# Degree counts in the second conv pass of a four-layer graph network: 39 source blocks on DVE as a bf16 add of halves and a reduce, 10 on ACT

### Which function is being tuned?

```python
x = _layernorm(x + _L0_gnn_ref(...))   # two graph convs: relu(segment_sum(x[src], dst) @ W_rel + b + x @ W_root)
x = _layernorm(x + _L1_gnn_ref(...))   # two weighted means over the edges, each with a small dense part
x = _layernorm(x + _L2_gnn_ref(...))   # by source: needs deg and dinv
x = _layernorm(x + _L3_gnn_ref(...))   # an edge network, summed by target
```

```python
deg = jax.ops.segment_sum(jnp.ones(row.shape, embed.dtype), row, num_segments=n)     # row is src
dinv = jnp.where(deg > 0, jax.lax.rsqrt(jnp.maximum(deg, 1.0)), 0.0)
```

### What does the change do?

`ACT_FROM` goes from 29 to 39: ACT counts 10 blocks of each line instead of 20. DVE counts 39, in two instructions instead of one: it adds the first 64 and the last 64 targets of each block, bf16 to bf16, into a new area `halves` (39 x 64 columns), and reduces that. The new area is cut out of the same tile `stream`, just ahead of the smaller `junk` areas, and the wait of the next pass's loads covers it. The values are small whole numbers.

```diff
-ACT_FROM = 29
-JUNK = (BLOCKS - ACT_FROM) * P
-assert 2 * WIDE_SLOTS * WIDE >= STREAMS * LINE + 2 * JUNK and PIECE_SLOTS == 2 * WIDE_SLOTS
+ACT_FROM = 39
+JUNK, HALVES = (BLOCKS - ACT_FROM) * P, ACT_FROM * (P // 2)
+assert 2 * WIDE_SLOTS * WIDE >= STREAMS * LINE + 2 * JUNK + HALVES and PIECE_SLOTS == 2 * WIDE_SLOTS
...
+        halves = stream[:, :].bitcast(BF16)[:, 2 * WIDE_SLOTS * WIDE - 2 * JUNK - HALVES:2 * WIDE_SLOTS * WIDE - 2 * JUNK]\
+            .rearrange("p (b d) -> p b d", d=P // 2)
...
-                    if 2 * (slot + 1) * WIDE > 2 * WIDE_SLOTS * WIDE - 2 * JUNK:
+                    if 2 * (slot + 1) * WIDE > 2 * WIDE_SLOTS * WIDE - 2 * JUNK - HALVES:
                         sp.wait_ge(deg_read, BLOCKS)
...
             def count_degrees(n):
                 dve.wait_ge(streamed[n % STREAMS], 16 * (n // STREAMS + 1))
-                node(v.tensor_reduce(deg_b[:, n % 2, 0:ACT_FROM],
-                                     counts_of(n % STREAMS)[:, 0:ACT_FROM * P].rearrange("p (b d) -> p b d", d=P),
-                                     AX.X, ALU.add))
+                of = counts_of(n % STREAMS)[:, 0:ACT_FROM * P].rearrange("p (b two d) -> p b two d", two=2, d=P // 2)
+                node(v.tensor_tensor(halves, of[:, :, 0, :], of[:, :, 1, :], ALU.add))
+                node(v.tensor_reduce(deg_b[:, n % 2, 0:ACT_FROM], halves, AX.X, ALU.add))
                 dve.wait_ge(deg_summed, n + 1)
```

### Where does the old version spend its time?

The page is one execution under the profiler, slowest core; times in us unless marked ns, Lnnn a source line. Parts: engine busy times, 40 slices in busy tenths (PEclk is TensorE's granted clock), DMA queues, the critical chain, the costliest instruction groups (busy, mean ns, idle before and its releaser), DMA issues.

```text
span 4313.4 us, 90312 instructions
## 1 busy us (share of the span) xinstructions
PE 3622.9 (84%) x36043; PEld 2714.0 (63%) x36044; DVE 2969.4 (69%) x5334; ACT 1680.0 (39%) x5041; POOL 1864.6 (43%) x1803
## 2 busy tenths in 40 slices
PE   7888888898887778888477786798889999999997
PEld 6888888888876653333222332598666666666665
DVE  8999999999877752444444444244667767777676
ACT  4888888888878840000000000000222222222222
POOL 1000000000000001577777777700777777777775
PEclk9999999999989989998688887799999999999998
DMA  3777777777866679999699999796444444444444
GB/s 145 290 288 293 296 277 293 280 294 288 314 213 228 225 252 380 334 287 288 157 260 260 285 257 294 180 390 233 116 118 121 118 120 119 122 117 120 116 124 93
DMA packets 431793, 969.03 MB, mean 225 GB/s; under 512 B 80335, under 2 KB 356585, under 8 KB 406025
## 3 DMA queue, kind: packets, MB, share of 16 engines
q1 hardware_dynamic: 371497, 899.18, 61.7%
q0 software_dynamic: 59872, 64.00, 7.9%
HBM read 641.05 MB, written 321.95 MB: 223 GB/s over the span
## 4 chain that ended last, share of the span: by engine, by line
POOL 29%; DVE 27%; PE 22%; issue 11%; ACT 8%; DMA 3%; POOLq 0%; DVEq 0%; ACTq 0%; SPq 0%
POOL recs_d L1955 16%; POOL e_rows L1979 13%; DVE tab L635 10%; ACT stream L2011 6%; DVE hot_s L632 5%; PE acc L2613 4%; DVE tab L630 4%; PE acc L2674 3%; PE acc L2685 2%; PE acc L2642 2%; PE acc L2580 2%; PE acc L2649 1%; PE acc L991 1%; PE acc L2660 1%; DMA stream<-w_d 1%
## 5 line engine op out<-in xcount | busy, mean ns | idle before, releaser
L1979 POOL DMA_INDIRECT e_rows<-parts_d,e_gidx x980 | 963.1, 983 | 505.0 <-issue 294.1
L1955 POOL DMA_INDIRECT recs_d<-recs,places_i x735 | 798.6, 1087 | 223.9 <-issue 223.9
L2580 PE MATMUL acc<-stream,tab 128*64 128x512 f32 (+1 forms) x2548 | 666.6, 619 | 59.0 <-DMA stream<-w_d 57.5
L889 PE MATMUL acc<-tab,hot_s 128*128 128x196 bf16 x3136 | 619.8, 249 | 68.2 <-DVE tab L635 31.5
L891 PE MATMUL acc<-tab,hot_s 128*128 128x98 bf16 x3136 | 585.4, 210 | 5.4 <-issue 5.4
L892 PE MATMUL acc<-tab,hot_s 128*128 128x98 bf16 x3136 | 584.3, 210 | 2.3 <-issue 2.3
L635 DVE TENSOR_TENSOR tab<-tab,weights 128x2352 bf16<-128x2352 bf16 x392 | 540.3, 1378 | 0.0
L784 ACT CAST a_line<-acc 128x392 bf16<-128x392 f32 x784 | 472.1, 602 | 125.7 <-PE acc L892 109.8
L2580 PEld LDWEIGHTS acc<-stream,tab 128*64 128x64 f32 x2548 | 203.1, 148 | 445.6 <-issue 378.0
L557 POOL DMA_INDIRECT fetch<-edges_in,row_of x50 | 67.0, 1341 | 956.7 <-DVE row_of L571 948.8
L784 ACT COPY w_half<-acc 128x392 f32<-128x392 f32 x784 | 474.8, 606 | 0.0
(11 more groups left out here) (284 smaller groups left out, 6797.5 us busy)
## 6 DMA issues: line engine op xcount, KB each, us to landing
stream<-w_d SPq DMA_DIRECT2D x168, 1792.0 KB, 21.1
w_d<-w_half SPq DMA_DIRECT2D x98, 1568.0 KB, 9.4
a_d<-a_line SPq DMA_DIRECT2D x49, 1568.0 KB, 5.8
stream<-a_d SPq DMA_DIRECT2D x49, 1568.0 KB, 6.8
stream<-at_d SPq DMA_DIRECT2D x84, 896.0 KB, 16.5
e_lowT<-recs_d SPq DMA_DIRECT2D x126, 448.0 KB
at_d<-at_runs SPq DMA_DIRECT2D x49, 896.0 KB, 4.1
at_d<-at_runs SPq DMA_DIRECT2D x49, 640.0 KB
```

What stands on the lines that cost most here:

```text
L889: mm(to, s, cols[:, 0:2, :].rearrange("p a n -> p (a n)"), start=k % 2 == 0, stop=True, skip_group_check=True)
L1955: pool.indirect_dma_start(recs_d, bass.IndirectOffsetOnAxis(places_i[:, i % 2, t:t + 1], 0), recs[:, i * TPB + t, :], None, bounds_check=S ...
L1979: pool.indirect_dma_start(e_rows[:, i % GRING, t, :], None, parts_d, bass.IndirectOffsetOnAxis(e_gidx[:, i * EG + t:i * EG + t + 1], 0)).t ...
L2580: last = mm(to[s % 2 * D:(s % 2 + 1) * D], table[:, s, :], wide_pieces[:, i % WIDE_SLOTS, 0:cols, :, d * P // 2:(d + 1) * P // 2], start=s ...
```

### How fast was the old version?

| what | value |
|---|---|
| median of 3 runs | 4312.65 us (4310.07 to 4320.18) |
| the profiled execution | 4315.21 us |
| its span, first to last instruction | 4313.4 us |
| mean granted TensorE clock | 0.921 of full speed |
| busy: PE, DVE, POOL, ACT | 3622.9, 2969.4, 1864.6, 1680.0 us |
| the `CONV2` pass, first reduce to last `take` | 1225.2 to 1566.1 us |

### Did it help?

Run time went down by 0.76%.

| | median | lowest to highest | ratio to before, 95% interval |
|---|---|---|---|
| before, 7 runs | 4315.77 us | 4306.95 to 4332.06 | |
| with the change, 7 runs | 4282.86 us | 4267.58 to 4298.86 | 0.9924 [0.9897, 0.995] |

The change makes the kernel faster by 33 us, 22 to 45 by the interval. The forecast was 4282, on the ground of 30.6 us. The profiled execution took 4267.58 us, 47.6 less than the one before; so one profile against another shows more than the medians do, and the stages have to be taken apart.

The account below looks back on a forecast made before the run. ACT's counts were taken to pace plain lines at 5.84 us, DVE and PE following. Gains of 0.2 + 6 x (1.06 + 4.0) = 30.6 us gave a median of 4282, range 4270 to 4292.

Parts of the forecast that it names:

- plain line: Line of the pass without norms or turning of nodes: DVE sets 4.80 us, in place of ACT's 5.84.
- first group: First six lines from 1232.54: 28.92 us against 29.16, 0.2 us gained, as DVE seldom waited there.
- part B: Last five lines of a group, before the norms: 24.12 us in place of 28.12, 4.0 us gained.
- line 7k + 1: Group's second line, with take and table copy: 6.09 us in place of 7.15, 1.06 us gained.
- first stretch of part A: Group's start to its next line's count, with PE's turn of the nodes: stays 9.31 us, set by PE.
- far bounds: Limits for the add's time: 0.92 us at one-source bf16 speed, 2.75 us at f32 speed.
- pattern group: Group from 1369.21 to 1413.79, 44.58 us, taken as the model for all six like groups.
- The rule against it: Skill page: a flush of about its own length less 266 ns follows each DVE operation, so the add costs far more.
- part A shrinks more: Rival: PE's turn and 14 matmuls run quicker, 1.5 us less per group, 40 us gained, 4273; chance 0.10.
- part A doesn't shrink: Rival: slow matmuls make DVE wait for the dense part, part A stays 16.46 us, 24 us gained, 4288; chance 0.10.
- The loads: SP's line loads land after 6.8 us, inside the 9.6 us until PE may want them: hidden, no cost.
- Nothing lost behind: Stages after the pass: all start earlier by what the pass loses, with nothing counted lost.

Follow-up runs that it names:

- e2: Changed kernel with ACT_FROM back at 29: DVE adds halves and reduces 29 blocks, ACT still counts 20; pass 341.0 us, against 340.9 before and 303.4 with the change.
- e1: Changed kernel without the add of halves: DVE counts 39 blocks with one reduce, ACT 10; pass 348.3 us, against 340.9 before and 303.4 with the change.
- e3: Changed kernel with the add of halves done twice into the same place; pass 372.0 us, against 303.4 with the change.
- e4: Changed kernel with six unused ACTIVATEs more on ACT after its counts of lines 7, 14 and 21; pass 306.6 us, against 303.4 with the change.
- e5: Changed kernel with ACT_FROM at 35, so DVE counts 35 blocks and ACT 14; median 4267.01 us, ratio to before 0.9875, pass 291.5 us.
- e6: Changed kernel with ACT_FROM at 37 and the halves folded once more before the reduce; median 4260.06 us, ratio to before 0.9862, pass 279.4 us.

### Why was the prediction right?

The time, 4282.86, is 0.9 us from the forecast, and the main part of its mechanism is the one forecast: plain lines at DVE's pace of 4.8 us. That the two agree so closely is partly luck: the runs scatter by some 30 us, and the pass gave 6.9 us more than I had worked out, 6.0 of them from a stretch that I had put at nothing. By the steps of the sum, each against the timelines (before, and after):

| step | forecast | measured |
|---|---|---|
| add of halves, 2496 columns | 1.45 us | 1.449 us |
| reduce, 2496 columns | 2.75 us | 2.753 us |
| plain line | 4.80 us | 4.79 us |
| first group, gain | 0.2 us | 36.49 - 36.25 = 0.24 us |
| five lines of part B, six groups, gain | 24.0 us | 168.26 - 144.49 = 23.77 us |
| line 7k + 1 with its table, six groups, gain | 6.4 us | 43.33 - 35.89 = 7.44 us |
| first stretch of part A, six groups, gain | 0 | 56.96 - 50.93 = 6.03 us |
| sum | 30.6 us | 37.48 us |

- **The price of the add.** The nearest rows, two bf16 TENSOR_TENSORs of other shapes, gave it to 4 ns (1453 against 1449). Neither of the far bounds was near. That the operands are runs of 64 columns with gaps of 64 made no difference.
- **The handover.** ACT leaves the path and DVE takes it; e2 and e1 show that neither part of the change does that alone, and e3 that each microsecond of DVE in a plain line is then a microsecond of the pass.
- **Line 7k + 1.** The 1.56 us for the take and the table copy stands in no row and is 0.1 too much: in the rows before they fill the time from 1384.20 to 1385.67, 1.47 us, and with the change from 1369.28 to 1370.74, 1.46. That is 0.6 us of the 1.0 that this step gave beyond the forecast; the rest is that the pattern group's line of 7.15 was shorter than the mean of the six, 7.22.
- **The rule against it.** The flush that the Trainium skill, page "VectorE: DVE Perf Modes", section "The DRAIN you can't avoid", puts behind each DVE operation cost nothing that the trace shows: the reduce starts 1.48 us after an add of 1.45 (1375.53 to 1377.01), and in e3 a second add as close behind the first. The trace disagrees with such a gap behind the end of an operation, 1.18 us behind an add of 1.45; whether the 1.45 us hold a flush within them, no row here tells.
- **The step that failed.** "The first 9.31 us stay, as PE sets them" was wrong. Two things meet at the product: PE's own way to it, and ACT's copy, which before the change starts 4.80 to 4.81 us after the start of every group. The 0.6 us that I read as ACT's slack were that copy, 0.58 us long. In three of the six groups PE stood 0.73 to 0.95 us for it, and ACT set the product at 5.42 us; the first line below is one of them. In two others TensorE's clock was 0.50, its 1.2 GHz level, from the turn to the product, as the second line shows, and PE itself came at 5.60, as in e3. In the pattern group both were there at 5.42 us: the copy had ended 0.03 us before, and PE's 14 matmuls, 2.1 us long at a mean clock of 0.56, took 2.08 at the same clock in the third of the six groups with the change, where ACT is early. So the group that I chose as the pattern was one in which PE hardly waits.

```profile
1273.10 1.07 PE L1001 MATMUL acc<-xT,mats 64*64 64x512 f32 x2 [0.73 <-ACT xT L1046]
```

```profile
1419.85:1425.38 5.53, 5.53 (x29) 4.79 (x29) 4.50 (x3) 5.53 (x36) 0.00 (x0) 0.50 0.00 0
```

With the change the copy starts at 1.89 us, PE's own way takes 4.54 to 4.62, and the stretch 8.45 to 8.50. Of the 6.03 us gained, 5.27 lie ahead of the product and 0.76 behind it. ACT's part is shown by e4 and e1. PE's part isn't explained: in e3, where TensorE stayed at 0.50 up to the product, the stretch was as long as before the change. The rival "part A shrinks more" named both, an ACT that is free earlier and a quicker turn with its 14 matmuls, and got 1.0 of its 1.5 us a group; its sum of 40 us is nearer to the pass's 37.5 than my 30.6. The reason that it gave for the quicker PE, that PE stands less in plain lines, has e1 against it: there PE waited 44.4 us for the takes, more than the 37.4 before, and its own way was as short, 4.50 to 4.62 us.
- **The rival "part A doesn't shrink".** Its mechanism, DVE waiting for a late dense part in line 7k + 1, didn't come in the two profiles of the change, where that line took 5.97 to 5.99 us. It came in e4 (7.36 us in one group), e5 (8.30 in two) and e6 (7.37 in one).
- **The loads.** They now land after 8.1 us in the middle, not 6.8, still inside the 9.6 us, and no engine's wait for them shows in the pass:

```profile
DMA to landing us min/median/max: 6.2/8.1/21.0
```

- **Nothing lost behind.** Right: the later stages keep their lengths within their own scatter, and the pass's gain reaches the end.

### What carries over to other kernels?

Where two engines share a count and meet in every round, the round lasts as long as the longer share; making one share cheaper pays only together with moving work to it, and it pays until the next engine is the longest (`ACT_FROM` at 39, then 35, then 37 with a second fold: 4.79, 4.40, 4.17 us a line, with PE at 4.07). A reduce at 1.04 ns a column is worth folding first with an add at 0.52, as here, as long as the values stay exact in the smaller type. And where a matmul follows another with no idle time in the trace, look for what else ended just then, and at the same place in the other groups: here a copy ended 0.03 us before the product in one group, and in three others PE's wait for it stood in the trace.

### What did the runs show of the hardware that I had not expected?

TensorE's granted clock around the turn moves from kernel to kernel and from group to group, and decides microseconds that the diff doesn't touch. With the wait of 4.04 us for the norms ahead, the turn took anything from 2.07 to 3.25 us. In e3 the clock was 0.50, the 1.2 GHz level, through the whole turn and 0.63 in the stretch behind it (length; PE, PEld, DVE, ACT, POOL; clock, DMA, GB/s); in e1 it was 0.50 in the turn and back at 0.98 behind it:

```profile
1406.40:1409.70 3.30, 3.26 (x15) 2.93 (x16) 3.23 (x3) 2.53 (x15) 0.00 (x0) 0.50 0.00 0
1409.70:1413.00 3.30, 3.30 (x16) 2.11 (x16) 2.96 (x3) 0.47 (x1) 0.00 (x0) 0.63 0.00 0
```

```profile
1378.30:1381.60 3.30, 3.25 (x15) 2.92 (x16) 3.30 (x1) 2.55 (x15) 0.00 (x0) 0.50 0.00 0
1381.60:1385.00 3.40, 2.54 (x18) 1.48 (x18) 2.91 (x4) 1.16 (x2) 0.00 (x0) 0.98 0.07 15
```

In e5, where PE stood only 2.71 to 2.75 us ahead of three turns, those ran in 1.74 us, at 1.00, the 2.4 GHz level, and the first stretch of the group fell to 8.23, 7.56 and 8.23 us; behind a wait of 2.83 us another turn took 3.24. In the first and the third of those groups the clock fell later instead, to a mean of 0.69 over 9 us around line 7k + 1, and that line took 8.30 us in place of 5.71, as DVE waited for the dense part. These two lines cost 5.2 us, and with the shorter first stretches against them they make up most of the 4.5 us by which e5 missed its forecast:

```profile
1308.50:1310.30 1.80, 1.77 (x16) 1.60 (x17) 1.77 (x2) 1.80 (x14) 0.00 (x0) 1.00 0.31 132
1316.00:1325.00 9.00, 9.00 (x67) 8.48 (x65) 6.14 (x10) 9.00 (x62) 0.00 (x0) 0.69 0.59 220
...
1486.80:1495.80 9.00, 9.00 (x66) 8.45 (x65) 6.17 (x10) 9.00 (x62) 0.00 (x0) 0.69 0.59 210
```

Why the clock falls in one group and not in the next isn't shown.
